# Folding a sparse spectrum block 1 first and in halves, with its exchanged row sent by DMA and the last block's differences on GpSimd

**Profile.** The page is one execution under the profiler, slowest core; times in us unless marked ns, Lnnn a source line. Parts: engine busy times, 40 slices in busy tenths (PEclk is TensorE's granted clock), DMA queues, the critical chain, the costliest instruction groups (busy, mean ns, idle before and its releaser), DMA issues.

```text
span 894.4 us, 21438 instructions; the slowest of 8 cores (892.6 to 894.4 us)
## 1 busy us (share of the span) xinstructions
PE 856.0 (96%) x7943; PEld 560.7 (63%) x7943; DVE 766.3 (86%) x981; ACT 356.8 (40%) x421; POOL 280.7 (31%) x328
## 2 busy tenths in 40 slices
PE   0889999999999999999999999999999999999998
PEld 0668456665757575756667575757566665767754
DVE  3988998898988989797988888897979898878884
ACT  4676765642433242433424333424333242424320
POOL 1225614342333141423333232414233342311321
PEclk9989999999999999999999999999999999999999
DMA  8857756525638382736465473928364645531614
GB/s 258 271 156 151 204 110 151 93 51 105 133 76 161 71 155 61 145 80 128 81 123 110 81 158 71 166 49 149 84 128 85 122 98 95 96 71 31 137 49 141
DMA packets 214119, 104.74 MB, mean 117 GB/s; under 512 B 201217, under 2 KB 201601, under 8 KB 212993
## 3 DMA queue, kind: packets, MB, share of 16 engines
q1 hardware_dynamic: 214016, 103.37, 54.0%
q10 hardware_dynamic: 2, 0.02, 0.0%
HBM read 36.26 MB, written 16.78 MB: 59 GB/s over the span
## 4 chain that ended last, share of the span: by engine, by line
PE 78%; DVE 8%; issue 5%; ACT 3%; DMA 3%; POOL 1%; SPq 0%; DVEq 0%; ACTq 0%; POOLq 0%
PE ps_D L567 43%; PE ps_D L614 22%; PE ps_Q L682 3%; PE ps_Q L671 3%; PE ps_P L636 3%; DMA wst<-wf 2%; PE ps_S L651 2%; DVE bnst L1122 1%; DMA R<-x 1%; PE ps_all L706 1%; PE ps_Q L636 1%; DVE R L1153 1%; PE ps_all L708 1%; PE ps_D L581 1%; ACT nb L870 1%
## 5 line engine op out<-in xcount | busy, mean ns | idle before, releaser
L451 POOL TENSOR_TENSOR R<-R,sbias 128x1024 f32<-128x1024 f32 x64 | 157.9, 2467 | 239.9 <-DVE sp L1184 118.1
L567 PE MATMUL ps_D<-wMX,pT 128*128 128x512 f16 x976 | 230.9, 379 | 0.5 <-DVE R L1153 0.5
L567 PE MATMUL ps_D<-wMY,pT 128*128 128x512 f16 x976 | 230.6, 379 | 0.0
L567 PEld LDWEIGHTS ps_D<-wMY,pT 128*128 128x128 f16 x976 | 95.5, 98 | 115.1
L567 PEld LDWEIGHTS ps_D<-wMX,pT 128*128 128x128 f16 x976 | 90.6, 98 | 101.0 <-issue 1.9
L614 PE MATMUL ps_D<-qT,wQX 128*128 128x256 f16 x1024 | 132.9, 273 | 0.0
L614 PE MATMUL ps_D<-qT,wQY 128*128 128x256 f16 x1024 | 132.7, 273 | 0.0
L1122 DVE BATCH_NORM_STATS2 bnst<-R 128x6 f32<-128x512 f32 x188 | 121.5, 679 | 4.5 <-DMA R<-x 1.5
L902 ACT ACTIVATE sp<-sc 128x1024 f16<-128x1024 f32 x64 | 67.6, 1057 | 141.9 <-DVE sc L1176 137.2
L1146 DVE SCALAR_TENSOR_TENSOR tk<-tk,nb 128x1024 f16<-128x1024 f16 x64 | 80.5, 1258 | 38.7 <-ACT tk L885 38.7
L420 POOL TENSOR_SCALAR rstd<-mv 128x1 f32<-128x1 f32 x94 | 23.5, 250 | 277.2 <-DVE mv L1128 275.1
(11 more groups left out here) (120 smaller groups left out, 938.9 us busy)
## 6 DMA issues: line engine op xcount, KB each, us to landing
R<-x SPq DMA_DIRECT2D x32, 512.0 KB, 6.7
out<-R SPq DMA_DIRECT2D x31, 512.0 KB, 2.9
wst<-wf SPq DMA_DIRECT2D x8, 1024.0 KB, 19.9
wqA<-wq SPq DMA_DIRECT2D x12, 512.0 KB, 8.2
tst<-tab SPq DMA_DIRECT2D x2, 1024.0 KB, 17.4
wqB<-wq SPq DMA_DIRECT2D x4, 512.0 KB, 7.5
pT<-tk SPq DMA_TRANSPOSE x65, 5.0
sbias<-bias SPq DMA_DIRECT2D x1, 512.0 KB, 15.1
```

Of the source, the lines that this page charges most:

```text
L451: gp.tensor_tensor(r[:, :], r[:, :], sbias[:, :], op=ALU.add).then_inc(m_b[k], 1)
L567: last = pe.matmul(out[:, :], t[:, 1024 * v + 128 * kb:1024 * v + 128 * kb + 128], w[:, 1024 * kb + 512 * h:1024 * kb + 512 * (h + 1)], st ...
```

**Timings so far.**

| | before |
|---|---|
| median of the runs | 896.39 us |
| lowest | 895.74 us |
| profiled execution | 895.89 us |
| its span on the slowest core | 894.4 us |
| TensorE busy | 856.0 us (96%) |
| VectorE busy | 766.3 us (86%) |
| ScalarE busy | 356.8 us (40%) |
| GpSimd busy | 280.7 us (31%) |
| granted TensorE clock, cores | 0.995 to 0.998 |

**Computes.**

```python
def ffn(x, w_freq_real, w_freq_imag, bias):
    w = jax.lax.complex(w_freq_real, w_freq_imag)
    x_freq = jnp.fft.fft(x, axis=-1)
    y_freq = jnp.einsum('bnd,do->bno', x_freq, w)
    return jnp.real(jnp.fft.ifft(y_freq, axis=-1)) + bias

def attn(x, wq):            # 16 heads of 64, linear attention with a causal mask
    q = (x @ wq).reshape(B, N, H, hd).transpose(0, 2, 1, 3)
    xh = x.reshape(B, N, H, hd)
    k, v = xh.transpose(0, 2, 3, 1), xh.transpose(0, 2, 1, 3)
    pre = jnp.tril(jnp.einsum('bhnd,bhdm->bhnm', q, k))
    return jnp.einsum('bhnm,bhmd->bhnd', pre, v).transpose(0, 2, 1, 3).reshape(B, N, D)

x = x + 0.5 * ffn(layernorm(x), w_freq_real, w_freq_imag, bias)
x = x + attn(layernorm(x), wq)
x = x + 0.5 * ffn(layernorm(x), w_freq_real, w_freq_imag, bias)
```

**Modification.** Block 1 is loaded and folded first, then 0, 2 and 3 (`BLOCKS`). Sums and differences go by halves of 1024 columns, each with its own load semaphore, and the first sum by quarters. The row that replaces row 0 of block 0 is no longer loaded to `wrow` and copied by ScalarE: two DMAs of ScalarE's queue write it into `wst0` after the sums of each half. The copies of single columns on GpSimd are gone; a one-column difference on VectorE (`ve_nyquist`) follows the sines and cosines in their place. GpSimd computes the differences of block 3. The evictions of the y = 0 banks, the splits of block 2 and the sums of block 3 stand in another order on VectorE and ScalarE. The last half of block 3 is split in two parts of 512 columns, and TensorE waits for the second only at bank 4. The squares for the norm (`gq`) come after, from `gX`, and are taken later; the load of the query weights waits for four of them, and all four squares of the first query-weight half follow the bank evictions.

```diff
+BLOCKS = (1, 0, 2, 3)
...
+        def fold_half(t, n, h):
+            return wst[t][:, 2048 * n + 1024 * h:2048 * n + 1024 * (h + 1)]
+
+        def sum_count(t, n):
+            return 2 * BLOCKS.index(t) + n + 2

...
-        def sy_spectrum(sy, t):
-            for n in range(2):
-                sy.dma_start(wst[t][:, 2048 * n:2048 * (n + 1)],
-                             d_wf[128 * t:128 * (t + 1), 2048 * n:2048 * (n + 1)]
-                             ).then_inc(m_dw[t], 16)
+        def sy_spectrum(sy, t, n):
+            sy.dma_start(wst[t][:, 2048 * n:2048 * (n + 1)],
+                         d_wf[128 * t:128 * (t + 1), 2048 * n:2048 * (n + 1)]
+                         ).then_inc(m_dw[t, n], 16)
+
+        def sy_spectrum_first(sy, t):
+            for c, done in ((0, m_dfirst), (512, m_dw[t, 0])):
+                sy.dma_start(
+                    wst[t][:, 0:2048].rearrange("p (h c) -> p h c", h=2)[:, :, c:c + 512],
+                    d_wf[128 * t:128 * (t + 1), 0:2048].rearrange(
+                        "p (h c) -> p h c", h=2)[:, :, c:c + 512]).then_inc(done, 16)
 
         @block.sync
         def _(sy):
-            sy.dma_start(wst[0][:, 0:2048], d_wf[0:128, 0:2048]).then_inc(m_dw[0], 16)
-            sy.dma_start(wst[0][:, 2048:4096], d_wf[0:128, 2048:4096]).then_inc(m_dim, 16)
+            sy_spectrum_first(sy, 1)
+            sy_spectrum(sy, 1, 1)
+            sy_spectrum(sy, 0, 0)
             sy_table(sy, 0)
-            for t in range(1, 4):
-                sy_spectrum(sy, t)
-                if t == 1:
-                    sy_table(sy, 1)
+            sy_spectrum(sy, 0, 1)
+            sy_table(sy, 1)
+            for t in range(2, 4):
+                for n in range(2):
+                    sy_spectrum(sy, t, n)
             sy.dma_start(smask[:, :], d_mask.ap()).then_inc(m_dsm, 16)
             sy.wait_ge(m_tu, 2)
             sy.wait_ge(m_tv, 2)
             for g in range(2):
                 sy_load(sy, g)
             sy.wait_ge(m_u, 8)
+            sy.wait_ge(m_gq, 4)
             sy_wq(sy, 0, wqA, 0)
...
-            for t in range(4):
-                w = wst[t]
-                gp.wait_ge(m_fs, t + 2)
-                gp.tensor_scalar(fold[:, 1024:1025], fold[:, 512:513], 1.0, None,
-                                 op0=ALU.mult).then_inc(m_pt, 1)
-                gp.tensor_scalar(fold[:, 1536:1537], fold[:, 0:1], 1.0, None,
-                                 op0=ALU.mult).then_inc(m_pt, 1)
-                gp.wait_ge(m_fd, t + 2)
-                gp.tensor_scalar(w[:, 0:1], w[:, 2048:2049], 1.0, None,
-                                 op0=ALU.mult).then_inc(m_pt, 1)
-                gp.tensor_scalar(w[:, 512:513], w[:, 2560:2561], 1.0, None,
-                                 op0=ALU.mult).then_inc(m_pt, 1)
-            gp.wait_ge(m_gy, 8)
+            for n in range(2):
+                gp.wait_ge(m_fs, sum_count(3, n))
+                gp.tensor_tensor(fold_half(3, n, 0), fold_half(3, n, 0), fold_half(3, n, 1),
+                                 op=ALU.subtract).then_inc(m_fg, 1)
+            gp.wait_ge(m_gy, 9)
...
-                for m in range(2):
+                for pos in range(2):
                     for n in range(2):
-                        step = 2 * m + n
-                        r0 = 2 * n + m
+                        step = 2 * pos + n
+                        r0 = 2 * n + BLOCKS[2 * y + pos] % 2
                         pe.wait_ge(m_gx, 4 * y + step + 1)
                         pe.wait_ge(m_gy, 4 * y + step + 1)
                         for b in range(8):
+                            if y and step == 3 and b == 4:
+                                pe.wait_ge(m_gx, 9)
+                                pe.wait_ge(m_gy, 9)
                             if y and step == 0:
                                 pe.wait_ge(m_ux, b + 1)
                                 pe.wait_ge(m_uy, b + 1)
...
+        def sc_row(se, n):
+            se.wait_ge(m_fs, sum_count(0, n))
+            se.dma_start(wst[0][0:1, 2048 * n:2048 * (n + 1)],
+                         d_wf[512:513, 2048 * n:2048 * (n + 1)]).then_inc(m_row[n], 16)
 
         def sc_spectrum(se, t, n):
-            i = 2 * t + n
-            se.wait_ge((m_gc, m_gs)[n], 2 * (t + 1))
+            se.wait_ge((m_gc, m_gs)[n], 3 * BLOCKS.index(t) + 3)
             r0 = 2 * n + t % 2
             se.activation(gX[t // 2][:, 1024 * r0:1024 * (r0 + 1)],
                           gf[:, 1024 * n:1024 * (n + 1)], AF.Copy,
                           scale=SPL - 1.0).then_inc(m_gx, 1)
+
+        def sc_spectrum_last(se, y):
+            se.wait_ge(m_gs, 12 + 2 * y)
+            c0 = 3072 + 512 * y
+            se.activation(gX[1][:, c0:c0 + 512], gf[:, 1024 + 512 * y:1536 + 512 * y], AF.Copy,
+                          scale=SPL - 1.0).then_inc(m_gx, 1)
+
+        def sc_spectrum_square(se, t, n):
+            i = 2 * BLOCKS.index(t) + n
+            r0 = 2 * n + t % 2
+            se.wait_ge(m_gx, i + 2 if i == 7 else i + 1)
             if i:
                 se.wait_ge(m_gq, i)
-            se.activation(vc[:, :], gf[:, 1024 * n:1024 * (n + 1)], AF.Square,
+            se.activation(vc[:, :], gX[t // 2][:, 1024 * r0:1024 * (r0 + 1)].bitcast(F32),
+                          AF.Square, scale=1.0 / (SPL - 1.0),
                           accum_out=gq[:, i:i + 1]).then_inc(m_gq, 1)
 
         def sc_first(se, i):
             x, b = i // 8, i % 8
             se.wait_ge(m_u, i + 1)
             if i == 8:
-                se.wait_ge(m_gs, 8)
+                se.wait_ge(m_gs, 14)
             se.activation(uX[x][:, 512 * b:512 * (b + 1)], bank(b), AF.Copy,
                           scale=SPL - 1.0).then_inc(m_ux, 1)

...
-            se.dma_start(wrow[0:1, :], d_wf[512:513, :]).then_inc(m_drow, 16)
-            se.wait_ge(m_drow, 16)
-            for n in range(2):
-                se.wait_ge(m_fs, n + 1)
-                se.copy(wst[0][0:1, 2048 * n:2048 * (n + 1)],
-                        wrow[0:1, 2048 * n:2048 * (n + 1)]).then_inc(m_row, 1)
-            sc_spectrum(se, 0, 0)
-            sc_table(se, 0)
-            sc_spectrum(se, 0, 1)
             sc_spectrum(se, 1, 0)
             sc_spectrum(se, 1, 1)
-            sc_table(se, 1)
-            sc_spectrum(se, 2, 0)
+            sc_row(se, 0)
+            sc_table(se, 0, 0)
+            sc_table(se, 0, 1)
+            sc_row(se, 1)
+            sc_spectrum(se, 0, 0)
+            sc_table(se, 1, 0)
+            sc_spectrum(se, 0, 1)
+            sc_table(se, 1, 1)
+            sc_spectrum_square(se, 1, 0)
             for i in range(4):
                 sc_first(se, i)
-            sc_spectrum(se, 2, 1)
+            sc_spectrum(se, 2, 0)
             for i in range(4, 8):
                 sc_first(se, i)
+            sc_spectrum_square(se, 1, 1)
+            sc_spectrum_square(se, 0, 0)
+            sc_spectrum(se, 2, 1)
+            sc_spectrum_square(se, 0, 1)
+            sc_spectrum_square(se, 2, 0)
             sc_spectrum(se, 3, 0)
-            sc_square(se, 0, 0)
-            sc_spectrum(se, 3, 1)
+            sc_spectrum_square(se, 2, 1)
+            sc_spectrum_square(se, 3, 0)
+            for y in range(2):
+                sc_spectrum_last(se, y)
+            sc_spectrum_square(se, 3, 1)
             for i in range(8, 16):
                 sc_first(se, i)
-            for j in range(1, 4):
+            for j in range(4):
                 sc_square(se, 0, j)
...
+        def ve_sums_first(ve, t):
+            for c, ready in ((0, m_dfirst), (512, m_dw[t, 0])):
+                ve.wait_ge(ready, 16)
+                ve.tensor_tensor(fold[:, c:c + 512], wst[t][:, c:c + 512],
+                                 wst[t][:, 1024 + c:1536 + c], op=ALU.add).then_inc(m_fs, 1)
+
+        def ve_sums(ve, t, n):
+            ve.wait_ge(m_dw[t, n], 16)
+            if BLOCKS.index(t):
+                ve.wait_ge(m_gc, 3 * BLOCKS.index(t))
+            ve.tensor_tensor(fold[:, 1024 * n:1024 * (n + 1)], fold_half(t, n, 0),
+                             fold_half(t, n, 1), op=ALU.add).then_inc(m_fs, 1)
+
+        def ve_differences(ve, t, n):
+            ve.wait_ge(m_fs, sum_count(t, n))
+            if t == 0:
+                ve.wait_ge(m_row[n], 16)
+            ve.tensor_tensor(fold_half(t, n, 0), fold_half(t, n, 0), fold_half(t, n, 1),
+                             op=ALU.subtract).then_inc(m_fd, 1)
+
+        def fold_columns(t, n):
+            if n:
+                return wst[t][:, 2048:3072], wst[t][:, 0:1024]
+            return fold[:, 0:1024], fold[:, 1024:2048]
+
+        def ve_fold_free(ve, t, n):
+            s = BLOCKS.index(t)
+            if s:
+                ve.wait_ge(m_gx, 2 * s - 1 + n)
+                ve.wait_ge(m_gy, 2 * s - 1 + n)
+
+        def ve_cosines(ve, t, n, y0=0, y1=2):
+            g4 = gf[:, 1024 * n:1024 * (n + 1)].rearrange("p (y t c) -> p y t c", y=2, t=2)
+            c3 = fold_columns(t, n)[0].rearrange("p (h y c) -> p h y c", h=2, y=2)
```

(142 more changed lines are left out.)

**After the run.** Run time went up by 0.83%.

The changed kernel took 903.37 us (median of the runs) beside 895.92 us for the kernel before on the same chip. The ratio is 1.0083, with a 95% interval of 1.0069 to 1.0097, so it is 7.4 us slower. A median here is that of all runs of a kernel, also of those in which one half of the chip ran at a lower clock, while every ratio, and every difference worked out from a ratio, goes by the undisturbed runs alone.

What follows compares the result with a forecast made beforehand. VectorE was taken to limit the matrix building, its gain reaching the end: 5.5 us with row loads of 3 us, about 2 us lost again at 5 us, net near 3 us. Predicted 893.5 us, range 889.5 to 899.0.

Steps and rivals of the forecast that it cites:

- a gain of 5.5 us: Bank evictions on VectorE: end near 60 us if each of two serial row loads takes 3 us.
- about 2 us lost again: Row loads on VectorE's path: 5 us assumed for each, leaving a net gain near 3 us.
- a smaller way to the other side: Query weights and input rows 2 and 3 requested some 7 us later, holding up the statistics; no cost in us given.
- The gain of the fold: Matrix building: VectorE is the limit, busy about 48 of 58 us; its gain should reach the end, net near 3 us.
- 2.3 us removed and 1.3 us added: VectorE's work: block 3's differences off, 2.3 us; one-column differences, about 0.8 us, and smaller pieces, half a microsecond, added.
- 15 us of matmuls: TensorE's second half: 64 matmuls some 0.23 us apart keep the net gain from being more than near 3 us.
- The 4.0 us of waiting that the change was to remove: TensorE's wait for `uY`: folding block 3 behind the evictions should take most of its 4.0 us.
- The row's load: Row by DMA into block 0: two loads in series on VectorE's path, 5 us taken for each; before, about 9 us.
- The case against: Each row takes 9 us, VectorE idles some 12 us, evictions end near 70 us, time about 900.5 us; no separate chance.

**Why the prediction was wrong.**

The forecast was 893.5 us, a gain of 3 us; the kernel lost 7.4 us. Its sum was: a gain of 5.5 us if each of the two loads of the exchanged row took 3 us and of 1 us if each took 6, about 2 us lost again because each takes 5, and nothing for the loads that are requested later. The first two figures give 1.5 us for each microsecond of a load, so at 5 us the loss from 5.5 is 3 us and the net gain 2.5; that slip is small beside the miss.

**The main cause of the measured loss.** Two new waits on transfers make up all of it. One is the row that two DMAs write into block 0 in the middle of the folding. VectorE waited 3.4 and 4.3 us for it; with the row DMAs left out, and the later loads requested early in both kernels, the ratio to the kernel before fell from 1.0040 to 0.9994, or 4.1 us. The other is that input rows 2 and 3 and the bias are now requested at 54 us instead of 41 us, since they stand behind a wait for four squares that only the query weights need. With just these loads put ahead of that wait the ratio fell from 1.0083 to 1.0040, or 3.9 us. With both waits taken away the kernel took 895.11 us, beside 895.55 us of the kernel before. A kernel with the whole computation, in which ScalarE copies the row as before and the loads are requested early, took 895.53 us beside 896.31 us.

**The later loads were named and given no price.** The prediction called them a smaller way to the other side, through the statistics' rows, and put the request some 7 us later; it was 13 us. It took what VectorE gains at its last eviction to reach the end, and so missed who waits. GpSimd halves the bias before it computes the first `rstd` of the layer norm, in program order. The bias is the last of seven transfers requested together and landed at 70.6 us, after the evictions. The halving took 2.8 us more, and the first `rstd` started at 73.6 us instead of 67.5 us. With the query weights and these loads held back in the kernel before (and the first query-weight square moved out of ScalarE's way) the time rose by 8.4 us, with evictions that ended on time. Of the 10.4 us between forecast and result this term is 3.9 us. It was to be read before the result: the new wait stands ahead of the requests in the diff, and the profile before shows GpSimd waiting for that very bias until 59.9 us, with 4.8 us to spare before the first `rstd`, while the new wait put the request off by 13 us.

**The gain of the fold was sized wrongly.** This is the other 6.5 us: with the later loads put right alone, the kernel was still 3.6 us slower than before, and not 3 us faster. The forecast had the last bank eviction end near 60 us with 3 us for each row load, and near 64.5 us with 6. With loads of 5.5 and 5.7 us it ended at 68.5 us on the median core, and with no row exchange at all and early loads at 64.4 us, only 1.2 us before that of the old kernel. Two things were missed.

One is VectorE itself. Without the row exchange its busy time up to the end of the evictions was 46.8 us instead of 47.4 us, so hardly any work came off, as was to be expected from 2.3 us removed and 1.3 us added. What came off was waiting, 4.6 us for ScalarE's row copies and 2.0 us for GpSimd's columns. But part of it came back as waiting for the spectrum itself: with the row copied by ScalarE, VectorE waited 10.7 us for loads of the spectrum on the median core, where the kernel before waited 8.6 us, while the DMA engines were fully busy (share 0.99 and 1.00 between 10 and 30 us). Its last split was ready at 56.7 us on the median core, only 2.1 us earlier than in the kernel before (58.8 us).

The other is TensorE's second half, the products of blocks 2 and 3. On the slowest core of that kernel VectorE was ready at 57.6 us and then waited 3.8 us for it. The forecast named its 15 us of matmuls as a limit, but put nothing for gaps in it. Measured without the row, TensorE did one step of four, stood 3.2 us for the next part of block 2, and resumed at a low clock: the first eight matmuls started about 0.43 us apart (from 49.2 to 52.3 us), the later ones 0.23 us apart. The 4.0 us of waiting that the change was to remove came back as 1.6 and 3.2 us. The low clock is no loss against the kernel before, which had it after its own 4.0 us wait; but the gain from being rid of it didn't come. What the whole rest of the change is worth is between a loss of 0.4 us and a gain of 1.4 us (ratio 0.9994, 0.9984 to 1.0004), not 5.5. Which of its parts gain and which lose wasn't tried, and neither was another place for the fold of block 2.

**The row's load was sized well, its price less so.** 5 us was assumed for each, and the chain of waits shows 5.5 and 5.7 us. That both loads stand in series on VectorE's path was right as well. The 2 us of the forecast were counted from loads of 3 us; against no exchange at all the row cost 4.1 us with the later loads early, and 5.0 us with them late. That the fault is the transfer and not the exchange is shown by the kernel with ScalarE's copies, in which VectorE waited 0.5 us. The 8 KB row was no quick errand on a queue of its own: it took 5.5 us while the DMA engines were fully busy (share 1.01 between 20 and 30 us). The Trainium skill, in "DMA: Bandwidth & Descriptors", section "Queues, rings and completion order", says that SyncE's and ScalarE's queues are rings on the same 16 engines, which take turns between the queues by whole packets. The 5.5 us under full engines are in line with that, but no run here shows the turns themselves or has the row load on idle engines, so how much of the 5.5 us is waiting for a turn stays open.

**The case against.** It had each row at 9 us and the time near 900.5 us, and so had the right sign for another reason, by luck: the rows never took 9 us.

**What to carry to other kernels.**

Before a wait is put ahead of a group of requests, look up what each request overwrites and who uses it first: here one buffer needed the wait, three others were held with it, and an engine that works in order passed the delay on to a chain that had nothing to do with them. A small operand wanted in the middle of a stream should be on the chip before the stream, and moved from there by an idle engine; fetched on demand it costs a whole transfer time at each step in series. And when VectorE is relieved, ask at once what the next engine then waits for: here TensorE did the first step of its second half early and then stood waiting for the second, whose fold came only behind the evictions.

**What the runs showed of the hardware.**

An 8 KB load took about as long from request to landing (5.5 and 5.7 us, with the DMA engines saturated) as the two 512 KB loads with which the stream begins (a median of 5.5 us in the table of DMA issues), so being small did not make it quick there. The bias, 512 KB, took 7.2 us on the slowest core when it was requested ahead of the query weights (6.7 to 9.3 us over the cores), and behind them 13.2 us in the changed kernel, 15.1 us in the kernel before and 15.6 us in the kernel before with its loads held.

TensorE's granted clock can fall after short idleness. In the kernel with neither row nor late loads it stood still from 46.0 to 49.2 us, and its clock was 0.76 on average from 50 to 55 us, with matmuls at 0.43 us, the 1.2 GHz level, until 52.3 us; then it was 1.00 again, 2.4 GHz, with 0.23 us. The 3.2 us of waiting thus cost about 1.6 us more (eight matmuls, 0.2 us each). But the same wait does not do this every time. In the kernel without the row but with late loads, seven of the eight cores stood for the same 3.2 us. Four of them went on at full clock, as core 0 does here, and took 13.8 us from there to the end of their evictions. The other three resumed at the low clock, as core 4 does, and took 15.3 to 16.5 us. These are the first three matmuls of core 0, then of core 4:

```profile
49.18 0.47 PE L714 MATMUL ps_all<-tU,gX 128*128 128x512 f32 x1 [3.15 <-DVE gY L1305]
49.49 0.40 PE L716 MATMUL ps_all<-tV,gY 128*128 128x512 f32 x1
49.72 0.40 PE L714 MATMUL ps_all<-tU,gX 128*128 128x512 f32 x1
...
49.59 0.77 PE L714 MATMUL ps_all<-tU,gX 128*128 128x512 f32 x1 [3.17 <-DVE gY L1305]
50.16 0.63 PE L716 MATMUL ps_all<-tV,gY 128*128 128x512 f32 x1
50.58 0.63 PE L714 MATMUL ps_all<-tU,gX 128*128 128x512 f32 x1
```

So a difference of 1 to 2 us in when the evictions end can come from the clock alone. The two kernels without the row, with evictions ending at 63.0 and 64.4 us on the median core, differ in this: after the wait four cores of the first stayed at full clock, while six of the second fell to the low one, at once or within some 2 us. What sets whether the clock falls after such a gap these runs do not show.
